# Where three weight matrices are split into parts: a decoder layer on one core

## The chip, the cores and the metric

One core of a Trainium2 chip. The metric is the device time of one launch in microseconds; 3 runs of the kernel before were timed and one more execution was profiled.

## The reference, cut to what matters

```python
x = x + self_attention(layernorm(x))
x = x + cross_attention(ctx_1024, layernorm(x))      # the stage of this change
x = x + feed_forward(layernorm(x))

def cross_attention(inputs, latent):                 # x: 16 x 224 x 512, inputs: 16 x 750 x 512
    q = rmsnorm((latent @ wq.T).reshape(B, S_q, 16, 64), q_norm_w)
    k = rmsnorm((inputs @ wk.T).reshape(B, S_kv, 4, 64), k_norm_w)
    v = (inputs @ wv.T).reshape(B, S_kv, 4, 64)
    attn = softmax(q @ k)                            # 4 query heads to each key head
    return (attn @ v) @ wo.T
```

All of it is float32.

## The kernel before

Float32 matrix products are made of three passes. Each operand is split into a high part, rounded to the type that TensorE (PE) multiplies fast, and a low part, the rest. `split_matmul` (lines 75 to 77) adds high x high, high x low and low x high. ScalarE (ACT) makes a high part by a copy into that type; VectorE (DVE) or GpSimd (POOL) makes the low part by a subtraction.

The four stages run one after the other: `self_attention`, `query_projection`, `cross_attention`, `feed_forward`. Each is a block, in which every engine has its own program, and the engines wait for each other by semaphores. A block ends when all its engines have, and the set of semaphores it used is then cleared in a short block of its own.

Weights are split by `split_weights` (line 108), in a block of its own: SP loads raw pieces into a ring of four buffers (line 124), ACT makes the high parts (line 130), DVE the low ones (line 136). `query_projection` calls it for wq (four pieces of 128x1024), `cross_attention` for wkv and wo (four and eight pieces of 128x512); the stage's own block begins when that one has ended.

`query_projection` works in 28 steps on tiles of 128 rows of x. PE's step t is project(t,0), turn(t+1), project(t,1): two halves of 12 matmuls of 512 columns each, with the four transpositions of the next x tile between them. `steps` runs two steps ahead of a loop over two steps, and two behind it. In ACT's step the order is: guess of the layernorm's root for tile t+1 (Ln and Exp, lines 857 and 858), copy and square of project(t,0) (lines 881, 882), high part of x tile t+1 (line 869), guess of the query norm's roots for t-1 (lines 863, 864), copy and square of project(t,1). DVE's step: variance(t+1) (lines 907 to 909), normalise(t+1), which refines the root by `refine_root` (lines 103 to 105) and scales x (line 914), mean_square(t-1) (line 924), the low part of x (line 919), refine(t-1) of the query roots (lines 929 to 931). POOL multiplies the projected rows by the roots (line 961) and stores them to `qn` (line 964). SP loads x tile t+1 in step t (line 814).

`cross_attention` begins with a front: SP loads four small norm weights (line 1214), context tiles 0 and 1 (line 1180), q in 16 transfers (line 1187), context tiles 2 and on. Buffers for context tiles are two. DVE's `constants()` sets ones, q_max and k_max (lines 1525 to 1528), eye4, own_tile and k_weight (1529 to 1532). For each of the six context tiles of a batch: ACT makes the high part (line 1360), POOL the low part (line 1551), PE projects keys and values, ACT copies them (line 1367) and makes the high part of tile n+2, POOL squares the keys (line 1557) once DVE's mean_squares (line 1445) has read the square before. A loop over the batches then takes up most of the stage.

Of the kernel before, what the change touches and what calls it, by code (L numbers as in the profile page):

```python
# [17 lines left out]
P = 128  # L18
# [737 lines left out]
def query_projection(nc, ident, x1, wq_t, qn, q_out, TILES=NT):  # L756
# [5 lines left out]
    with semaphores(nc) as new_semaphore, ExitStack() as ctx:  # L762
# [10 lines left out]
        split_weights(nc, "q_w", [(wq_t[:, k, :], wq[0][:, k, :], wq[1][:, k, :]) for k in range(KD)])  # L773
# [19 lines left out]
        own_dve, own_act = sem("own_dve"), sem("own_act")  # L793

        def steps(eng, front0, step, last, restart=lambda: None):

            front0()
            step(0, 0, True, False)
            step(1, 1, True, True)
            with eng.Fori(0, (TILES - 4) // 2) as j:  # L800
                restart()
                for u in range(2):
                    step(2 * j + 2 + u, u, True, True)
            step(TILES - 2, 0, True, True)
            step(TILES - 1, 1, False, True)
            last()
# [4 lines left out]
        def _(sp):  # L811
# [15 lines left out]
        def _(pe):  # L827
# [7 lines left out]
            def project(t, par, n):  # L835
                pe.wait_ge(xt_low, t + 1)
# [15 lines left out]
        def _(act):  # L852
# [31 lines left out]
            def step(t, par, front, back):  # L884
                if front:
                    root_guess(t + 1)
                copy_raw(t, par, 0)
                if front:
                    high(t + 1, 1 - par)
                if back:  # L890
                    q_root_guess(t - 1, 1 - par)
                copy_raw(t, par, 1)

            def front0():
                root_guess(0)
                high(0, 0)
# [5 lines left out]
        def _(dve):  # L902
# [53 lines left out]
        def _(pool):  # L956
# [9 lines left out]
            def step(t, par, front, back):  # L966
                if back:
                    scale(t - 1, 1 - par)

            steps(pool, lambda: None, step, lambda: scale(TILES - 1, (TILES - 1) % 2))  # L970
# [9 lines left out]
def cross_attention(nc, ident, ctx_t, qn, x1, wkv_t, wo_t, norm_w, x2, NB=BATCH):  # L980
# [14 lines left out]
    with semaphores(nc) as new_semaphore, ExitStack() as ctx:  # L995
# [6 lines left out]
        def sem(name):  # L1002
# [4 lines left out]
        wkv = pair("wkv", [P, KD, 2 * KVW])  # L1007
        wo = pair("wo", [P, NWO, D])
# [168 lines left out]
        def _(sp):  # L1177
# [260 lines left out]
        def _(dve):  # L1438
            own = Own(dve, own_dve)

            def mean_squares(b, n):
                dve.wait_ge(square_done, at(b, CT, n + 1))
                if n == 0:
                    wait(dve, root_done, at(b - 1, 1, 1))
                dve.tensor_reduce(mean_sq[:, n * KVH:(n + 1) * KVH], square[:, :, :], AX.X, ALU.add).then_inc(mean_done, 1)
# [76 lines left out]

            def constants():
# [24 lines left out]
        def _(pool):  # L1548
# [5 lines left out]
            def squares(b, n):  # L1554
# [3 lines left out]
                if n + 2 < CT:  # L1558
# [937 lines left out]
def build(nc, t):  # L2496
# [8 lines left out]
    with nc.sbuf_tensor("ident", [P, P], F32) as ident, semaphores(nc) as lasting:  # L2505
# [3 lines left out]
        query_projection(nc, eye, x1, t["wq_t"], qn, q_out)  # L2509
        cross_attention(nc, eye, t["ctx_t"], qn, x1, t["wkv_t"], t["cross_wo_t"], (t["q_norm_w"], t["k_norm_w"]), x2)  # L2510
# [34 lines left out]
```

## Time and profile before

| | us |
|---|---|
| median of 3 runs | 3635.81 |
| fastest of 3 runs | 3633.17 |
| profiled execution | 3633.43 |
| its span, first to last instruction | 3631.8 |

The profiled execution's time lies 1.6 us above its span. Times in the rows below count from the start of the span. In a timeline each row is: start, duration, engine, line, operation, output and inputs, and in brackets how long the engine stood idle before it and what ended that. SPq, POOL and so on are the queues that issue DMAs; their rows show the issue, not the transfer.

### The profile page before, as it was taken

To read this page: it belongs to the slowest core of one execution; us is meant where nothing else is said; L and a number is where in the kernel's file an instruction comes from. 1 tells how busy PE (TensorE), PEld (TensorE's weight loads), DVE (VectorE), ACT (ScalarE), POOL (GpSimd) and SP (SyncE) were. 2 spreads that over 40 slices of the span, in tenths; PEclk is the share of its full clock that TensorE was granted. 3 is DMA by queue.
4 is the path that set the end of the run, shared out by engine and by line. 5 is a ranking of instruction groups with operands and counts; after the bars stand their busy time and mean duration, and the time that the engine had idled before them with its cause. 6 is when DMAs were issued, how large, how long until landed. Compare 5 with 4: busy or idle time off the path is not lost. (4 is left out here: it accounts for less than half of the span.)

```text
span 3631.8 us, 57783 instructions
## 1 busy us (share of the span) xinstructions
PE 3158.3 (87%) x17440; PEld 2311.0 (64%) x17440; DVE 2460.2 (68%) x4323; ACT 1942.6 (53%) x4463; POOL 1304.6 (36%) x1170
## 2 busy tenths in 40 slices
PE   6999999889489999999999999999955999990699
PEld 4777777567366666666666666666534888780487
DVE  7888888567466666666666666666757665776653
ACT  4677777545344455444455554445434335777763
POOL 3333333223255555555555555555531110000000
PEclk9999999889799999999999999999977999995799
DMA  1111111033311111111111111111034455879674
GB/s 62 42 31 31 31 31 41 26 116 127 98 44 40 45 43 34 42 34 47 39 45 45 32 42 34 47 39 45 18 129 157 142 173 176 281 279 356 244 257 156
DMA packets 286100, 336.09 MB, mean 93 GB/s; under 512 B 137616, under 2 KB 162192, under 8 KB 284304
## 3 DMA queue, kind: packets, MB, share of 16 engines
q1 hardware_dynamic: 281072, 313.58, 27.6%
q0 software_dynamic: 4896, 20.97, 1.5%
q8 instruction: 55, 0.90, 0.1%
q14 instruction: 77, 0.63, 0.1%
HBM read 221.22 MB, written 113.25 MB: 92 GB/s over the span
## 5 line engine op out<-in xcount | busy, mean ns | idle before, releaser
L1570 POOL TENSOR_TENSOR b_summed<-b_summed,b_expo 125x448 f32<-125x448 f32 x512 | 606.2, 1184 | 391.2 <-ACT b_expo L1396 368.2
L1484 DVE TENSOR_REDUCE b_neg_max<-b_max 112x1 fp32r<-112x750 f32 x512 | 480.1, 938 | 386.1 <-PE b_max L1287 384.1
L1396 ACT ACTIVATE b_expo<-b_score 125x448 f32<-125x448 f32 x768 | 405.1, 542 | 524.6 <-PE b_score L1307 512.6
L1287 PE MATMUL b_max<-b_k_split,b_q_twice 128*112 128x512 f32 (+1 forms) x1024 | 299.7, 374 | 78.0 <-DVE b_neg_max L1484 77.7
L1321 PE MATMUL b_pv<-b_expo,b_v 125*64 125x224 f32 x3072 | 349.1, 363 | 0.0
L1307 PE MATMUL b_score<-b_q_twice,b_k_split 128*125 128x448 f32 x768 | 296.7, 386 | 28.7 <-ACT b_expo L1396 28.6
L711 POOL TENSOR_TENSOR a_prob<-a_prob,a_inv_total 112x448 f32<-112x448 f32 (+1 forms) x128 | 164.8, 1309 | 348.6 <-DVE a_inv_total L637 348.6
L1287 PEld LDWEIGHTS b_max<-b_k_split,b_q_twice 128*112 128x112 f32 x1024 | 146.8, 176 | 222.2 <-DVE b_neg_max L1484 152.4
L1307 PE MATMUL b_score<-b_q_max,b_k_max 128*125 128x448 f32 x768 | 281.5, 367 | 0.0
L1321 PEld LDWEIGHTS b_pv<-b_expo,b_v 125*64 125x64 f32 x3072 | 198.7, 137 | 114.9 <-issue 51.7
L75 PE MATMUL d_prod<-f_wd_high,f_d_ot_high 128*128 128x512 f32 x336 | 132.9, 396 | 123.5 <-DVE f_d_ot_low L2444 123.5
L498 ACT ACTIVATE a_prob<-a_prob,a_neg_max 112x112 f32<-112x112 f32 (+1 forms) x512 | 215.2, 427 | 3.6 <-DVE a_inv_total L637 1.9
L75 PE MATMUL b_piece<-b_wkv_high,b_cpair_high 128*125 128x512 f32 x384 | 154.8, 403 | 40.2 <-POOL b_cpair_low L1551 37.9
L1367 ACT ACTIVATE b_kv<-b_piece 125x512 f32<-125x512 f32 x96 | 57.4, 598 | 246.4 <-PE b_piece L77 246.4
L1307 PEld LDWEIGHTS b_score<-b_q_twice,b_k_split 128*125 128x125 f32 x768 | 143.1, 186 | 69.4 <-ACT b_expo L1396 40.6
L1570 POOL TENSOR_TENSOR b_summed<-b_expo 125x448 f32<-125x448 f32 x128 | 148.1, 1157 | 107.7 <-ACT b_expo L1396 107.6
L1989 ACT ACTIVATE f_g_out<-g_prod 128x512 f32<-128x512 f32 x156 | 92.8, 595 | 165.3 <-PE g_prod L77 164.6
L75 PE MATMUL a_shared<-a_wqkv_high,a_xnt_high 128*112 128x512 f32 x384 | 159.2, 415 | 16.6 <-DVE a_wqkv_low L646 9.4
L1489 DVE TENSOR_TENSOR b_q_max<-b_piece,b_own_tile 4x448 fp32r<-4x448 f32 x128 | 78.2, 611 | 137.3 <-PE b_piece L1294 135.3
L1557 POOL TENSOR_TENSOR b_square<-b_kv 125x256 f32<-125x256 f32 x96 | 59.0, 614 | 269.9 <-ACT b_kv L1367 156.6
L75 PEld LDWEIGHTS d_prod<-f_wd_high,f_d_ot_high 128*128 128x128 f32 x336 | 63.4, 189 | 141.5 <-issue 121.0
L77 PE MATMUL a_shared<-a_wqkv_low,a_xnt_high 128*112 128x512 f32 x384 | 152.7, 398 | 0.0
(314 smaller groups left out, 8626.3 us busy)
## 6 DMA issues: line engine op xcount, KB each, us to landing
b_q<-qn SPq DMA_DIRECT2D x512, 56.0 KB, 2.0
b_craw<-in_ctx_t_dram SPq DMA_DIRECT2D x96, 250.0 KB, 2.8
gate<-f_g_out SPq DMA_DIRECT2D x84, 256.0 KB, 2.0
f_g_in<-gate SPq DMA_DIRECT2D x42, 512.0 KB, 4.2
up<-f_g_out SPq DMA_DIRECT2D x72, 256.0 KB, 2.4
f_o_u<-up SPq DMA_DIRECT2D x36, 512.0 KB, 8.6
f_d_p<-gated SPq DMA_DIRECT2D x72, 256.0 KB, 4.4
f_d_u<-up SPq DMA_DIRECT2D x72, 256.0 KB, 4.6
```

Of the source, the lines that this page charges most:

```text
L75: pe.matmul(out, sh, mh, start=start, stop=False)
L77: return pe.matmul(out, sh, ml, start=False, stop=stop)
L498: act.activation(prob[g][:, h, c], prob[g][:, h, c], ACT.Exp, bias=neg_max[:, q, h:h + 1], scale=SCALE, accum_out=total[:, q, h:h + 1]).th ...
L711: pool.tensor_tensor(pr[:, :, c0:c1], pr[:, :, c0:c1], inv_total[:, q, :, None].broadcast_to([TQ, GH, c1 - c0]), ALU.mult).then_inc(prob_d ...
L1287: m = pe.matmul(max_bank[0:TQ, c0:c1], q_twice[:, h, q * TQ:(q + 1) * TQ], k_split[:, j, c0:c1], start=True, stop=True)
L1307: m = pe.matmul(bank, keys[:, j, cols], queries[:, 2 * u:2 * u + 2, :].rearrange("p h t -> p (h t)"), start=i == 0, stop=i == 1)
L1321: m = pe.matmul(pv_bank[u % 2][h * XD:(h + 1) * XD, 0:SEQ], v[:, t, j, :], expo[place(u, t)][:, h * SEQ:(h + 1) * SEQ], start=t == 0, stop ...
L1396: act.activation(expo[place(u, t)][:, :], score_bank[t % 2][0:CW, 0:2 * SEQ], ACT.Exp).then_inc(exp_done, 1)
L1484: dve.tensor_reduce(neg_max[:, s:s + 1], max_bank[0:TQ, 0:CTX], AX.X, ALU.max, negate=True).then_inc(max_done, 1)
L1489: dve.tensor_tensor(q_max[0:4, 2 * u:2 * u + 2, :].rearrange("p h t -> p (h t)"), piece_bank[BANK[("x", u)]][0:4, 0:2 * SEQ], own_tile[:, ...
L1570: pool.tensor_tensor(summed[u % 2][:, :], first_[:, :], second[:, :], ALU.add).then_inc(summed_done, 1)
L1989: act.activation(out_of(n), prod_bank[n % 4][:, :], ACT.Copy).then_inc(copied, 1)
```

## The change

The wq pieces are no longer split in a block of their own. The projection's block loads x tile 0, then four raw pieces; ACT makes the high parts, with the high part of x tile 0 behind the first; DVE makes the low parts of pieces 0 and 2, POOL those of 1 and 3. PE waits for all four before project(0,0). wkv and wo are loaded by twelve transfers that SP issues in step 0 of the projection, behind x tile 1. In each of steps 0 to 3 ACT makes three of the high parts, at three places of its step, and POOL three of the low parts behind its multiply. `steps` takes four steps out in front of the loop in place of two. The layernorm's root in the projection is refined by three tensor_scalar instructions with the root as a per-partition factor. In cross-attention the context tiles 0 and 1 are loaded ahead of the norm weights, and for the first batch DVE makes the low parts of the context tiles in place of POOL: tiles 0 and 1 ahead of the first memset, 2 and 3 ahead of that of k_max, 4 and 5 in mean_squares of tiles 1 and 2.

```diff
 def query_projection(...):
-        split_weights(nc, "q_w", [(wq_t[:, k, :], wq[0][:, k, :], wq[1][:, k, :]) for k in range(KD)])
+        wq_raw = sb("wq_raw", [P, KD, NWQ])
+        later_raw = sb("later_raw", [P, len(later), HALF])
+        PER_STEP = len(later) // 4
...
+        def later_jobs(t):
+            if not isinstance(t, int) or t >= 4:
+                return []
+            return range(t * PER_STEP, (t + 1) * PER_STEP)
...
             step(0, 0, True, False)
-            step(1, 1, True, True)
-            with eng.Fori(0, (TILES - 4) // 2) as j:
+            for t in range(1, 4):
+                step(t, t % 2, True, True)
+            with eng.Fori(0, (TILES - 6) // 2) as j:
...
                 if front:
                     load(t + 1, 1 - par)
-            steps(sp, lambda: load(0, 0), step, lambda: None)
+                if isinstance(t, int) and t == 0:
+                    for i, (src, hi, lo) in enumerate(later):
+                        sp.dma_start(later_raw[:, i, :], src).then_inc(later_in[i], 16)
+
+            def front0():
+                load(0, 0)
+                for k in range(KD):
+                    sp.dma_start(wq_raw[:, k, :], wq_t[:, k, :]).then_inc(w_in[k], 16)
...
             def project(t, par, n):
+                if isinstance(t, int) and t == 0:
+                    pe.wait_ge(w_low, KD)
...
                 copy_raw(t, par, 0)
+                later_highs(t, 0)
                 if front:
                     high(t + 1, 1 - par)
                 if back:
                     q_root_guess(t - 1, 1 - par)
+                later_highs(t, 1)
                 copy_raw(t, par, 1)
+                later_highs(t, 2)
+
+            def later_highs(t, n):
+                for i in later_jobs(t)[n:n + 1]:
+                    src, hi, lo = later[i]
+                    act.wait_ge(later_in[i], 16)
+                    act.activation(hi, later_raw[:, i, :], ACT.Copy).then_inc(later_high, 1)
             def front0():
                 root_guess(0)
-                high(0, 0)
+                for k in range(KD):
+                    act.wait_ge(w_in[k], 16)
+                    act.activation(wq[0][:, k, :], wq_raw[:, k, :], ACT.Copy).then_inc(w_high, 1)
+                    if k == 0:
+                        high(0, 0)
...
-                refine_root(dve, own, root[:, :], var[:, :], newton[:, :])
+                own.done(dve.tensor_scalar(newton[:, :], var[:, :], root[:, 0:1], root[:, 0:1], ALU.mult, ALU.mult))
+                own.done(dve.tensor_scalar(newton[:, :], newton[:, :], -0.5, 1.5, ALU.mult, ALU.add))
+                own.done(dve.tensor_scalar(root[:, :], newton[:, :], root[:, 0:1], None, ALU.mult))
...
                 normalise(0, 0)
-                low(0, 0)
+                for k in range(0, KD, 2):
+                    dve.wait_ge(w_high, k + 1)
+                    dve.tensor_tensor(wq[1][:, k, :], wq_raw[:, k, :], bits(wq[0][:, k, :]), ALU.subtract).then_inc(w_low, 1)
+                    if k == 0:
+                        low(0, 0)
...
                 if back:
                     scale(t - 1, 1 - par)
+                for i in later_jobs(t):
+                    src, hi, lo = later[i]
+                    pool.wait_ge(later_high, i + 1)
+                    pool.tensor_tensor(lo, later_raw[:, i, :], bits(hi), ALU.subtract).then_inc(later_low, 1)
+
+            def front0():
+                for k in range(1, KD, 2):
+                    pool.wait_ge(w_high, k + 1)
+                    pool.tensor_tensor(wq[1][:, k, :], wq_raw[:, k, :], bits(wq[0][:, k, :]), ALU.subtract).then_inc(w_low, 1)
 def cross_attention(...):
-        split_weights(nc, "b_w", [(wkv_t[:, k, :], wkv[0][:, k, :], wkv[1][:, k, :]) for k in range(KD)]
-                      + [(wo_t[:, k, :], wo[0][:, k, :], wo[1][:, k, :]) for k in range(NWO)])
...
             def front0():
+                for n in range(2):
+                    load_ctx(0, n)
                 for half in range(2):
                     for i, w in enumerate(norm_w):
                         sp.dma_start(weights[half * XD:(half + 1) * XD, i:i + 1], ...).then_inc(w_in, 16)
-                for n in range(2):
-                    load_ctx(0, n)
...
             def mean_squares(b, n):
                 dve.wait_ge(square_done, at(b, CT, n + 1))
                 if n == 0:
                     wait(dve, root_done, at(b - 1, 1, 1))
+                if isinstance(b, int) and b == 0 and 0 < n < 3:
+                    low_ctx(0, n + 3)
...
             def constants():
+                for n in range(2):
+                    low_ctx(0, n)
                 dve.memset(ones[:, :], 1.0)
                 dve.memset(bits(q_max[0:XD, :, :]), 0.0)
+                for n in range(2, 4):
+                    low_ctx(0, n)
                 own.done(dve.memset(bits(k_max[0:XD, :, :]), 0.0))
...
             def squares(b, n):
-                if n + 2 < CT:
+                if n + 2 < CT and not (isinstance(b, int) and b == 0):
                     low_ctx(b, n + 2)
...
-            def front0():
-                for n in range(2):
-                    low_ctx(0, n)
-                first(do)
-            steps(pool, front0, slot, lambda: add_exponentials(NB - 1, U - 1, CT - 1))
+            steps(pool, lambda: first(do), slot, lambda: add_exponentials(NB - 1, U - 1, CT - 1))
```

## Rows read from the trace of the kernel before

**Rows 1.** The page, part 1: busy us (share of the span) x instructions.
```profile
PE 3158.3 (87%) x17440; PEld 2311.0 (64%) x17440; DVE 2460.2 (68%) x4323; ACT 1942.6 (53%) x4463; POOL 1304.6 (36%) x1170
```

**Rows 2.** Timeline of PE: start us, us, engine line op, xcount [idle before <-releaser].
```profile
742.49 1.12 PE L832 MATMUL q_turn<-ident,q_x 128*128 128x128 f32 x4 [20.62 <-DVE q_x L914]
745.02 0.80 PE L75 MATMUL q_proj<-q_wq_high,q_xnt_high 128*128 128x512 f32 x1 [1.41 <-DVE q_xnt_low L919]
...
972.84 0.46 PE L75 MATMUL b_piece<-b_wkv_high,b_cpair_high 128*125 128x512 f32 x1 [0.78 <-ACT b_kv L1367]
```

**Rows 3.** Timeline of SP: DMA issues.
```profile
726.55 1.80 SPq L124 DMA_DIRECT2D q_w_raw<-in_wq_t_dram  x4
737.10 50.70 SPq L814 DMA_DIRECT2D q_x<-x  x10
...
931.87 1.76 SPq L124 DMA_DIRECT2D b_w_raw<-in_wkv_t_dram  x4
...
948.81 0.56 SPq L1214 DMA_DIRECT2D b_weights<-in_q_norm_w_dram  x1
...
960.42 6.89 SPq L1180 DMA_DIRECT2D b_craw<-in_ctx_t_dram  x4
```

**Rows 4.** Windows by stretch: busy us of each engine, granted clock, DMA share.
```profile
core 0: us, PE busy (x) PEld busy (x) DVE busy (x) ACT busy (x) POOL busy (x), PEclk, DMA share, GB/s
931.80:948.80 17.00, 0.00 (x0) 0.00 (x0) 8.03 (x12) 7.52 (x12) 0.00 (x0) 0.50 0.60 185
```

**Rows 5.** Tiles q_w_raw and b_w_raw: duration ns min/median/max, first and last start.
```profile
L130 ACT ACTIVATE q_wq_high<-q_w_raw x4: 1057/1058/1059, 730.4 to 734.2; 128x1024 fp32r<-128x1024 f32 x4
L136 DVE TENSOR_TENSOR q_wq_low<-q_w_raw,q_wq_high x4: 1224/1225/1226, 731.5 to 735.3; 128x1024 fp32r<-128x1024 f32 x4
...
L130 ACT ACTIVATE b_wo_high<-b_w_raw x8: 631/631/632, 939.0 to 946.9; 128x512 fp32r<-128x512 f32 x8
```

**Rows 6.** Timeline of ACT.
```profile
734.18 1.06 ACT L130 ACTIVATE q_wq_high<-q_w_raw 128x1024 fp32r<-128x1024 f32 x1 [0.17 <-DMA q_w_raw<-in_wq_t_dram]
...
963.21 0.62 ACT L1360 ACTIVATE b_cpair_high<-b_craw 128x500 fp32r<-128x500 f32 x1 [1.89 <-DMA b_craw<-in_ctx_t_dram]
...
964.22 0.61 ACT L1360 ACTIVATE b_cpair_high<-b_craw 128x500 fp32r<-128x500 f32 x1
```

**Rows 7.** Tile b_cpair_low, 950 to 985 us.
```profile
L1551 POOL TENSOR_TENSOR b_cpair_low<-b_craw,b_cpair_high x6: 1234/1272/4521, 954.7 to 973.3; 128x500 fp32r<-128x500 f32 x6
```

**Rows 8.** Timelines of POOL and DVE at two places, and tile q_newton.
```profile
771.17 1.90 POOL L961 TENSOR_TENSOR q_qout<-q_raw,q_q_root 128x1024 f32<-128x1024 f32 x1 [3.14 <-DVE q_q_root L931]
772.71 0.38 DVE L103 TENSOR_TENSOR q_newton<-q_root 128x1 f32<-128x1 f32 x1 [0.51 <-ACT q_root L858]
...
789.77 1.90 POOL L961 TENSOR_TENSOR q_qout<-q_raw,q_q_root 128x1024 f32<-128x1024 f32 x1 [3.04 <-DVE q_q_root L931]
790.48 0.15 DVE L909 TENSOR_SCALAR q_var<-q_moments 128x1 f32<-128x1 f32 x1
...
L103 DVE TENSOR_TENSOR q_newton<-q_root x28: 159/168/376, 741.3 to 909.4; 128x1 f32<-128x1 f32 x28
```

**Rows 9.** Timelines of ACT, DVE and PE in one step of the projection.
```profile
797.27 0.20 ACT L857 ACTIVATE q_root<-q_var 128x1 f32<-128x1 f32 x1
798.35 0.55 DVE L914 TENSOR_SCALAR q_x<-q_x,q_moments,q_root 128x512 f32<-128x512 f32 x1
799.02 0.65 PE L832 MATMUL q_turn<-ident,q_x 128*128 128x128 f32 x4
```

**Rows 10.** Timeline of DVE at the front of cross-attention.
```profile
949.70 3.04 DVE L1526 MEMSET b_q_max<- 64x3584 f32 x1 [0.69 <-issue]
...
959.29 1.43 DVE L1530 COPY b_own_tile<-ident 4x448 f32<-4x448 f32 x1
960.65 0.14 DVE L1532 TENSOR_TENSOR b_k_weight<-b_weights 128x1 f32<-128x1 f32 x1
```

**Rows 11.** Timelines of DVE and POOL: the mean and the square of context tiles.
```profile
977.21 0.42 DVE L1445 TENSOR_REDUCE b_mean_sq<-b_square 125x4 f32<-125x256 f32 x1 [3.37 <-POOL b_square L1557]
...
980.36 0.61 POOL L1557 TENSOR_TENSOR b_square<-b_kv 125x256 f32<-125x256 f32 x1 [3.18 <-ACT b_kv L1367]
```

More of the change, by code:

```diff
@@ L753, with query_projection @@
 NT = BATCH * SEQ // P
-def query_projection(nc, ident, x1, wq_t, qn, q_out, TILES=NT):
+def query_projection(nc, ident, x1, wq_t, later, qn, q_out, TILES=NT):
     NWQ = XH * XD
@@ L793, in query_projection @@
         own_dve, own_act = sem("own_dve"), sem("own_act")
+        w_in = [sem(f"w_in{k}") for k in range(KD)]
+        w_high, w_low = sem("w_high"), sem("w_low")
+        later_in = [sem(f"later_in{i}") for i in range(len(later))]
+        later_high, later_low = sem("later_high"), sem("later_low")
+        def later_jobs(t):
+            if not isinstance(t, int) or t >= 4:
+                return []
+            return range(t * PER_STEP, (t + 1) * PER_STEP)
         def steps(eng, front0, step, last, restart=lambda: None):
@@ L798, in steps @@
             step(0, 0, True, False)
-            step(1, 1, True, True)
-            with eng.Fori(0, (TILES - 4) // 2) as j:
+            for t in range(1, 4):
+                step(t, t % 2, True, True)
+            with eng.Fori(0, (TILES - 6) // 2) as j:
                 restart()
                 for u in range(2):
-                    step(2 * j + 2 + u, u, True, True)
+                    step(2 * j + 4 + u, u, True, True)
             step(TILES - 2, 0, True, True)
@@ L818, in step @@
                     load(t + 1, 1 - par)
-            steps(sp, lambda: load(0, 0), step, lambda: None)
+                if isinstance(t, int) and t == 0:
[5 more added lines that the diff above has]
+                    sp.dma_start(wq_raw[:, k, :], wq_t[:, k, :]).then_inc(w_in[k], 16)
+            steps(sp, front0, step, lambda: None)
         def half(t):
@@ L968, in step @@
                     scale(t - 1, 1 - par)
-            steps(pool, lambda: None, step, lambda: scale(TILES - 1, (TILES - 1) % 2))
+                for i in later_jobs(t):
[6 more added lines that the diff above has]
+                    pool.tensor_tensor(wq[1][:, k, :], wq_raw[:, k, :], bits(wq[0][:, k, :]), ALU.subtract).then_inc(w_low, 1)
+            steps(pool, front0, step, lambda: scale(TILES - 1, (TILES - 1) % 2))
             for par in range(2):
@@ L977, with cross_attention @@
 KVW = KVH * XD
-def cross_attention(nc, ident, ctx_t, qn, x1, wkv_t, wo_t, norm_w, x2, NB=BATCH):
+def cross_attention(nc, ident, ctx_t, qn, x1, wkv, wo, norm_w, x2, NB=BATCH):
     q_v = qn.rearrange("b (q p) (h d) -> b p q h d", p=TQ, d=XD)
@@ L2508, in build, with pair @@
         self_attention(nc, eye, t["x"], t["wqkv_t"], t["self_wo_t"], t["theta_base"], t["log_xi"], t["pi_gate"], t["e_gate"], x1)
-        query_projection(nc, eye, x1, t["wq_t"], qn, q_out)
-        cross_attention(nc, eye, t["ctx_t"], qn, x1, t["wkv_t"], t["cross_wo_t"], (t["q_norm_w"], t["k_norm_w"]), x2)
+        with ExitStack() as ctx:
+            def pair(name, shape):
+                return [ctx.enter_context(nc.sbuf_tensor(f"b_{name}_{part}", shape, F32R)) for part in ("high", "low")]
+            wkv, wo = pair("wkv", [P, KD, 2 * KVW]), pair("wo", [P, 2 * XG, D])
+            later = ([(t["wkv_t"][:, k, :], wkv[0][:, k, :], wkv[1][:, k, :]) for k in range(KD)]
+                     + [(t["cross_wo_t"][:, k, :], wo[0][:, k, :], wo[1][:, k, :]) for k in range(2 * XG)])
+            query_projection(nc, eye, x1, t["wq_t"], later, qn, q_out)
+            cross_attention(nc, eye, t["ctx_t"], qn, x1, wkv, wo, (t["q_norm_w"], t["k_norm_w"]), x2)
         feed_forward(nc, eye, x2, t["w_gate"], t["w_up"], t["w_down"], xn, wd, g_dram, u_dram, p_dram, t["out"])
```

6 lines of the change are left out of this document (4 added, 2 removed).

## The prediction

> **What bounds the kernel now.** I read the page first: TensorE (PE) is busy for 87% of the span [rows 1]. So time can be won only where PE stands still. The windows by stretch and the PE timeline then show two such places around the query projection. The first: PE's first transposition of the projection comes after 20.62 us of idle time and its first projection matmul at 745.02 [rows 2]. The weight split comes first (SP issues its loads at 726.55), and only when its block has ended, at 737.10, does SP ask for the first tile of x [rows 3]. The reader is to see two serial chains, weights and then x, though neither needs the other. The second: between 931.80 and 948.80 PE has nothing at all, while ACT and DVE work 7.52 and 8.03 us on the twelve 128x512 pieces of wkv and wo [rows 4]. Cross-attention's own first DMA follows at 948.81, 16.94 us after the split's first at 931.87 [rows 3].
>
> **Edit 1, query weights beside the first tile.** Everything is counted from 726.55, where the block now begins. x is asked for first. From x's issue to the first transposition took 742.49 - 737.10 = 5.39 us [rows 2, 3], so PE transposes at 731.9 and, at 1.1 us as before, is done at 733.1. ACT then makes the x tile's high part until 733.9; high parts of wq cost 1.06 us each [rows 5]. The first is made earlier, and the other three follow: 733.9 + 3 x 1.06 = 737.0. Their loads are not late: the last of wq was there at 734.18 [rows 6], and one x load in front adds well under 1 us.
>
> The low parts: DVE takes pieces 0 and 2 (1.22 us each [rows 5]), POOL pieces 1 and 3. No POOL row has this form; its 128x500 subtraction takes 1.27 [rows 7], so 2.5 us (low end 1.90, the 128x1024 multiply [rows 8]). POOL can start piece 1 at 734.9. Do both engines run at once? DVE's two-input instruction at 772.71 took 0.38 us instead of its median 0.17 and ended at 773.09, just when POOL's, begun at 771.17, ended (773.07) [rows 8]. So I let them take turns: 734.9 + 2.5 + 1.2 + 2.5 = 741.1, and project(0,0), which now waits for all four, begins at 741.2. Before it was 745.02: **gain 3.8 us**. Run at once they give 739.9 (gain 5.1); if x lands a little late behind its rivals for the queue, the gain is 3.
>
> **Edit 2, later weights beside steps 0 to 3.** Twelve loads of 256 KB move onto SP between the loads of tiles 1 and 2. Tile 2 is not needed until a step later, and 3 MB behind 2 MB of wq are in well before PE's step 0 has run: I cost them at nothing (if that cover is gone, tile 2's load waits behind 3 MB, some 7 us; wq's 2 MB came in under 8 us [rows 3, 6]). ACT gets three copies of 0.63 us per step [rows 5]. Nine steps lie between the turns of 742.49 and 799.02, so a step is 6.28 us [rows 2, 9]. The step's loop is nearly closed: ACT's root guess at 797.27 releases DVE, whose normalised tile begun at 798.35 and 0.55 long releases PE's turn at 799.02 with nothing to spare [rows 9]. The third copy stands just in front of the next root guess, with the roots, the normalisation and the turn queued behind it: 0.55 us for each of the four steps, 2.2 us. The other two delay the high part of the next x tile, whose low part PE needs only after project(t,1), nearly half a step; I cost them at nothing (uncovered: up to 0.6 us a step).
>
> POOL gets three subtractions, 3 x 1.27 = 3.8 us, beside its 1.90 multiply [rows 7, 8] and a DMA issue: about 7 us in a 6.28 us step. It falls behind by about 1 us a step, and no one waits for its results that soon. But DVE's query-root refinement (lines 929 to 931: two SBUF inputs each, the form of line 103 that waited) now meets POOL's subtractions in steps 2, 3 and 4, where before POOL waited for it and could not collide. What waits behind it: the next variance, then the root guess, then the turn. One wait is at most one subtraction, 1.27 us; about 0.95 of it would reach PE after what slack the variance has: 3 x 0.95 = 2.8 us. **Cost of edit 2's stay in the steps: 5.0 us.** Bounds: 2 (ACT alone) and 8 (two waits instead of one in each of the three steps, 2 + 3 x 2).
>
> **Edit 3, roots by per-partition factors.** Three instructions give way to three. Line 103 took 0.38 where it met POOL and 0.17 in the median; a one-element tensor_scalar with constants took 0.15 at 790.48 in the midst of a POOL multiply that ran from 789.77 to 791.67 [rows 8]. So this edit keeps steps 1 to 4 from a further wait, and in the other steps is worth nearly nothing. I cost it at 0 (bounds: minus 0.6, plus 4 if these forms wait too, a rival below).
>
> **Edit 4, the removed split before cross-attention.** It takes 948.81 - 931.87 = **16.94 us** with it [rows 3]. Now what is late next, counted from that block's first DMA. Context tiles 0 and 1 come earlier (the four small weight loads step behind them), and so does PE's first matmul. But tiles 2 and 3 are still issued behind 16 loads of q, at 960.42 - 948.81 = 11.6 us [rows 3]; so ACT's high parts of 2 and 3 start at 963.21 - 948.81 = 14.4 and a little over 15.4 (say 15.5) and last 0.61 [rows 6]. DVE makes those low parts now, and they stand in its `constants()` in front of the k_max memsets: low 3 is done at 15.5 + 0.61 + 0.7 = 16.8 us. Then come two memsets, the eye, own_tile and k_weight. Before, from the end of the q_max memset (949.70 + 3.04) to the end of k_weight (960.65 + 0.14) they took 8.05 us [rows 10]. 1.1 of this I take off, because own_tile's copy took 1.43 while a POOL subtraction ran and that is gone. So DVE is free at 23.8. What is queued behind: mean_squares(0,0), 0.42; POOL's square of tile 1, 0.61 [rows 11]; then DVE's low part of context tile 4, 0.7 (twelve of that size took 8.03 [rows 4]); with hand-overs (0.1 each) 26.0. Tile 4's projection on PE began at 972.84 - 948.81 = 24.0 before [rows 2], so it is 2.0 later within the block. Tiles 2 and 3 on PE, from 15.8 and 3.8 each, end at 23.4 and don't bind; 2.6 us are left there even if PE's clock falls in its longer wait for tile 2. From then on the chain is as before. **Net gain 16.94 - 2.0 = 14.9 us.** Bounds: 17.5 (tile 4 not held back, low part on DVE instead of POOL 0.6 faster) and 11 (also tile 5's low part, one square and one mean later, binds, and cold matmuls behind it).
>
> **Sum.** 3.8 - 5.0 + 0 + 14.9 = 13.7 us. The profiled execution took 3633.43, so 3619.7. The median of the three runs shown is 3635.81 and the fastest 3633.17, so the profiled run stands 2.4 below the median; I add that to the upper end only.
>
> **The rivals.**
> (a) DVE and POOL hardly hinder each other (one-off waits, not a queue): 5.1 - 2.0 + 16 = 19, 3614.5. For it: line 103's median of 0.17 beside a shortest of 0.16 [rows 8]. Against: 0.38 and its end at POOL's end.
> (b) Cross-attention's prologue gives back more, since DVE is now in series with context tiles, constants, squares and means: 3.8 - 5.0 + 9 = 8, 3625.5. For it: POOL and DVE hand each other the squares one by one. Against: from tile 5 on, PE's 3.8 us a tile exceed that exchange.
> (c) The new root instructions wait for POOL as well: up to 1.27 in each of steps 1 to 4, some 4 us net: 3623.7. For it speaks no row; against it the 0.15 us one inside POOL's multiply. The Trainium skill (SBUF — State Buffer, "Who interferes with whom") says that tensor_scalar can enter a mode with two ports, and that whichever of it and GpSimd's instruction issues first then blocks the other fully; by this rule (c) would hold, while the trace so far does not agree for one element.
> (d) Slower: the three refinements at lines 929 to 931 each wait for another subtraction, 3.8 us, and with ACT's 0.55 cost 4.4 a step over five steps: 22 against 18.7 gained, 3636.7. It decides from 18.7/5 = 3.7 us a step. Against: POOL has only three subtractions a step and itself waits for the refinement in between.
> (e) The split's time reappears whole as other waits: 3633. Against: PE was idle in it throughout [rows 4].
>
> **How the numbers follow.** Forecast 0.55 (own range 3615 to 3625), (a) 0.18, (b) 0.12, (c) 0.10, (d) 0.03, (e) 0.02. The range takes in (a) to (c) with their bounds: 3611 to 3628. All cases except remote ones lie within 2% (73 us, about what a measurement of this kernel can tell from no change): faster 0.01, same 0.97, slower 0.02.
>
> **What would show it.** project(0,0) some 14.7 us after the block's first load; turns of steps 0 to 5 farther apart than 6.28, together by 5; line 929 longer than 0.17 in steps 2 to 4; cross-attention's first DMA one block end after the projection, and tile 4's projection 26 us behind it, waiting for DVE. Wrong it is if the turns keep their distance, or if tile 4 waits for its copy as before.

## The result, and the profile after

| | before | after |
|---|---|---|
| median of 20 runs each, us | 3634.22 | 3627.73 |
| span of the profiled execution, us | 3631.8 | 3627.3 |

The ratio is 0.9985, with a 95% interval of 0.9978 to 0.9992: 3 to 8 us less, where the forecast was 13.7 less. The median lies just inside the forecast's range (3611 to 3628) and 8 us above its point. One of the 20 runs before took 4748.68, the others 3629.0 to 3635.9.

The stretch that the change touches can be cut into four stages at rows of the timelines: from the projection block's first load to project(0,0); from the first turn in the steps to the sixth; from there to the last, the 27th; from cross-attention's first DMA (before: the first load of the split in front of it) to ACT's copy of context tile 5.

| us | before | after | difference | forecast |
|---|---|---|---|---|
| first load to project(0,0) | 18.47 | 14.09 | -4.4 | -3.8 |
| turn 1 to turn 6 | 31.05 | 44.70 | +13.65 | +5.0 |
| turn 6 to turn 27 | 130.38 | 134.16 | +3.8 | 0 |
| cross-attention's first DMA to copy of tile 5 | 47.82 | 32.79 | -15.0 | -14.9 |
| whole stretch, first load to copy of tile 5 | 253.14 | 251.80 | -1.3 | -13.7 |

Of the rest of the stretch, project(0,0) to the first turn is 0.6 us longer, and from the last turn to cross-attention's first DMA it is 21.18 us both times. So both removed splits gave what they should, and the steps took nearly all of it back. First two neighbouring turns of the kernel before:

```profile
755.33 0.66 PE L832 MATMUL q_turn<-ident,q_x 128*128 128x128 f32 x4
761.54 0.65 PE L832 MATMUL q_turn<-ident,q_x 128*128 128x128 f32 x4
```

Then the timelines of SP and PE after: the two blocks' first loads, project(0,0), the turns, and cross-attention's context tiles 0, 2, 3 and 4 on PE.

```profile
725.08 0.35 SPq L827 DMA_DIRECT2D q_x<-x  x1
...
944.09 0.81 SPq L1226 DMA_DIRECT2D b_craw<-in_ctx_t_dram  x2
...
739.17 0.79 PE L75 MATMUL q_proj<-q_wq_high,q_xnt_high 128*128 128x512 f32 x1 [7.34 <-POOL q_wq_low L1019]
...
750.80 0.66 PE L853 MATMUL q_turn<-ident,q_x 128*128 128x128 f32 x4 [0.55 <-DVE q_x L952]
...
760.86 1.12 PE L853 MATMUL q_turn<-ident,q_x 128*128 128x128 f32 x4 [3.79 <-DVE q_x L952]
...
770.85 1.11 PE L853 MATMUL q_turn<-ident,q_x 128*128 128x128 f32 x4 [2.28 <-DVE q_x L952]
...
780.90 0.96 PE L853 MATMUL q_turn<-ident,q_x 128*128 128x128 f32 x4 [2.22 <-DVE q_x L952]
...
788.75 0.66 PE L853 MATMUL q_turn<-ident,q_x 128*128 128x128 f32 x4
...
948.88 0.79 PE L75 MATMUL b_piece<-b_wkv_high,b_cpair_high 128*125 128x512 f32 x1 [16.91 <-DVE b_cpair_low L1573]
...
959.96 0.79 PE L75 MATMUL b_piece<-b_wkv_high,b_cpair_high 128*125 128x512 f32 x1 [3.93 <-DVE b_cpair_low L1573]
...
966.22 0.47 PE L75 MATMUL b_piece<-b_wkv_high,b_cpair_high 128*125 128x512 f32 x1 [0.78 <-ACT b_kv L1413]
...
970.02 0.47 PE L75 MATMUL b_piece<-b_wkv_high,b_cpair_high 128*125 128x512 f32 x1 [0.78 <-ACT b_kv L1413]
```

Before, turns stood 6.2 us apart and hardly waited. Now three of them wait 2.2 to 3.8 us for DVE's normalisation (line 952, which was 914), and stand 10 us apart. The timelines of DVE, POOL and ACT in that place say why:

```profile
756.27 0.27 DVE L949 TENSOR_SCALAR q_newton<-q_var,q_root 128x1 f32<-128x1 f32 x1 [1.66 <-ACT q_root L881]
756.58 0.15 DVE L950 TENSOR_SCALAR q_newton<-q_newton 128x1 f32<-128x1 f32 x1
756.77 0.21 DVE L951 TENSOR_SCALAR q_root<-q_newton,q_root 128x1 f32<-128x1 f32 x1
757.02 3.79 DVE L952 TENSOR_SCALAR q_x<-q_x,q_moments,q_root 128x512 f32<-128x512 f32 x1
...
767.77 0.27 DVE L949 TENSOR_SCALAR q_newton<-q_var,q_root 128x1 f32<-128x1 f32 x1 [2.93 <-ACT q_root L881]
...
768.27 0.21 DVE L951 TENSOR_SCALAR q_root<-q_newton,q_root 128x1 f32<-128x1 f32 x1
768.52 2.28 DVE L952 TENSOR_SCALAR q_x<-q_x,q_moments,q_root 128x512 f32<-128x512 f32 x1
...
773.24 0.17 DVE L967 TENSOR_TENSOR q_q_newton<-q_q_root 128x16 f32<-128x16 f32 x1
...
756.80 1.28 POOL L1014 TENSOR_TENSOR b_wkv_low<-q_later_raw,b_wkv_high 128x512 fp32r<-128x512 f32 x1
758.03 2.48 POOL L1014 TENSOR_TENSOR b_wo_low<-q_later_raw,b_wo_high 128x512 fp32r<-128x512 f32 x2
763.91 1.91 POOL L1003 TENSOR_TENSOR q_qout<-q_raw,q_q_root 128x1024 f32<-128x1024 f32 x1 [3.40 <-DVE q_q_root L969]
766.13 0.60 POOL L1006 DMA_DIRECT2D qn<-q_qout  x1 [0.31 <-POOL q_qout L1003]
766.75 3.75 POOL L1014 TENSOR_TENSOR b_wo_low<-q_later_raw,b_wo_high 128x512 fp32r<-128x512 f32 x3
773.90 1.90 POOL L1003 TENSOR_TENSOR q_qout<-q_raw,q_q_root 128x1024 f32<-128x1024 f32 x1 [3.40 <-DVE q_q_root L969]
...
772.00 0.60 ACT L892 ACTIVATE q_xnt_high<-q_turn 128x512 fp32r<-128x512 f32 x1 [1.79 <-PE q_turn L853]
```

The normalisation took 0.55 us before [rows 9]. At 757.02 it takes 3.79 and ends at 760.81, 0.30 after POOL's three subtractions (756.80 to 760.51); at 768.52 it takes 2.28 and ends at 770.80, 0.30 after the next three (766.75 to 770.50). The one-element instructions of the new root, just ahead of the second of these and in the midst of POOL's row, take 0.27, 0.15 and 0.21 (767.77 to 768.48), as everywhere in this kernel. The refinement of the query roots, where the prediction saw the collision, has 0.17.

Two more things are to be read here. First, the loop closes. From one POOL multiply (763.91) to the next (773.90) are 9.99 us: multiply, DMA issue, three subtractions to 770.50, the normalisation's end at 770.80, the turn at 770.85, ACT's high part at 772.00, DVE's low part and the three refinements at 773.24, and the multiply again. POOL can't fall behind, since its multiply waits for the refinement: the step grows instead. The turn is a link of this loop, and at the lower clock it takes 1.11 us in place of 0.66. Second, the windows between turns (the first line is the stretch with the wait of 3.79; from 780.90 on no subtraction is left):

```profile
750.80:760.86 10.06, 6.27 (x28) 4.82 (x29) 7.80 (x14) 5.91 (x15) 6.47 (x5) 0.99 0.23 78
760.86:770.85 9.99, 7.71 (x28) 6.02 (x29) 6.29 (x14) 4.94 (x12) 6.25 (x5) 0.84 0.25 80
...
780.90:788.75 7.85, 7.82 (x28) 6.06 (x29) 4.55 (x14) 2.29 (x7) 2.50 (x2) 0.78 0.23 84
788.75:795.11 6.36, 6.26 (x28) 4.82 (x29) 4.72 (x14) 3.27 (x9) 2.67 (x2) 1.00 0.20 64
```

Behind a wait of 2.2 to 3.8 us PE's granted clock falls to its lower level (1.2 GHz of 2.4) for part of the next stretch: 0.84, 0.83 and 0.78 on average. From 780.90 to 788.75 PE is busy all along and needs 7.85 us for what took 6.2 before, so a wait that is over costs another 1.6 us afterwards.

The five intervals are 6.75, 10.06, 9.99, 10.05 and 7.85, against 6.21 on average before: 0.54 + 3.85 + 3.78 + 3.84 + 1.64 = 13.65, the whole loss of the stage.

### The profile page after: what moved, and what is told of

Read it like the earlier page. It is cut to its first block and busy times, and to the rows that moved or that the text cites. A ratio compares the mean times of both kernels' runs of the same rounds, so it can differ in the third digit from the quotient of the medians.

```text
span 3627.3 us, 57697 instructions
## 1 busy us (share of the span) xinstructions
PE 3163.9 (87%) x17440; PEld 2314.6 (64%) x17440; DVE 2464.5 (68%) x4315; ACT 1937.2 (53%) x4463; POOL 1314.4 (36%) x1178
## 5 line engine op out<-in xcount | busy, mean ns | idle before, releaser
L76 PE MATMUL b_piece<-b_wkv_high,b_cpair_low 128*125 128x512 f32 x384 | 152.9, 398 | 0.0
```

What stands on the lines that cost most here:

```text
L76: pe.matmul(out, sl, mh, start=False, stop=False)
```

## The experiments

Theory A: POOL's subtractions hold DVE up, at the normalisation or wherever DVE happens to be, and for as long as POOL's row of them lasts. Rivals: ACT's copies in the steps (B), the new root instructions (C), cross-attention's front (D). All kernels start from the kernel after, except e4_query_only and e7_before_again, which start from the one before. Stages are those of the table above; a ratio is taken against runs of the kernel before made beside that kernel, so it is not quite the quotient of the medians shown.

| us | to project(0,0) | turns 1 to 6 | 6 to 27 | cross | whole stretch | median | ratio to before, 95% |
|---|---|---|---|---|---|---|---|
| before | 18.47 | 31.05 | 130.38 | 47.82 | 253.14 | 3634.22 | |
| after | 14.09 | 44.70 | 134.16 | 32.79 | 251.80 | 3627.73 | 0.9985 (0.9978 to 0.9992) |
| e1_old_root | 13.90 | 46.60 | 130.27 | 32.49 | 249.08 | 3626.10 | 0.9983 (0.9974 to 0.9992) |
| e2_gated | 14.10 | 36.65 | 133.61 | 32.49 | 242.53 | 3619.64 | 0.9959 (0.9945 to 0.9972) |
| e3_spread | 14.04 | 30.61 | 129.81 | 32.63 | 233.54 | 3613.41 | 0.9937 (0.9923 to 0.9950) |
| e4_query_only | 13.92 | 30.80 | 130.15 | 47.85 | 248.50 | 3626.67 | 0.9981 (0.9972 to 0.9990) |
| e5_dve_lows | 12.06 | 30.90 | 129.83 | 32.56 | 231.82 | 3612.76 | 0.9933 (0.9920 to 0.9947) |
| e6_front | 11.76 | 30.62 | 129.87 | 27.07 | 224.92 | 3605.00 | 0.9920 (0.9907 to 0.9934) |
| e7_before_again | 18.51 | 31.06 | 130.39 | 48.26 | 253.81 | 3636.9 (one run) | |
| e8_quarters | 14.12 | 37.61 | 133.22 | 33.17 | 244.59 | 3618.8 (one run) | |
| e9_late_lows | 13.95 | 32.73 | 129.56 | 32.87 | 235.57 | 3617.6 (one run) | |
| e10_no_gate | 14.00 | 37.19 | 141.19 | 32.58 | 250.75 | 3629.0 (one run) | |

**The root as before.** Edit 3 undone.

```diff
-own.done(dve.tensor_scalar(newton, var, root, root, ALU.mult, ALU.mult))   # and the two behind it
+refine_root(dve, own, root[:, :], var[:, :], newton[:, :])
```

> The changed kernel with the old root refinement (three instructions on tiles, lines 103 to 105). In the changed kernel's trace the turns 1 to 6 of the projection span 44.70 us (31.05 before) and turns 6 to 27 span 134.16 (130.38 before). Theory A (factors read per partition cost 0.15 us more a step, and it is the normalisation's 512-element tensor_scalar, not the refinement's form, that meets POOL's subtractions): turns 6 to 27 go back to 130.4, turns 1 to 6 stay at 43 to 45, with line 103 or the normalisation waiting 2 to 4 us in steps 1 to 3; some 3.8 us less than the changed kernel, 3624. Theory B (the new root form brought the waits about): turns 1 to 6 fall to 36 or less as well; 3614. Theory C (the slower loop has another cause, as the loop's new start): turns 6 to 27 stay at 134.

The loop went back from 134.16 to 130.27 us, and the first steps grew from 44.70 to 46.60, a little beyond the expected 43 to 45: now line 103 lasted 1.02, 3.98, 1.87 and 2.20 us in four steps, and the normalisation never waited (0.55). The longest:

```profile
754.77 3.98 DVE L103 TENSOR_TENSOR q_newton<-q_root 128x1 f32<-128x1 f32 x1 [1.94 <-ACT q_root L881]
```

So edit 3 frees the roots' refinement from POOL, and the wait moves a few instructions down. In the steps without subtractions its three instructions cost more than the old ones: 0.27, 0.15 and 0.21 against three of 0.16 to 0.17, about 0.15 us a step, and the 21 intervals of the loop grew by 0.18 each. In that loop the normalisation too takes up to 0.68 where it meets POOL's DMA issue (at 807.11, beside an issue from 806.97 to 807.56); before and here it has 0.55 in every step.

**Subtractions behind the normalisation.** POOL begins its three subtractions only when DVE has normalised.

```diff
 pool.wait_ge(later_high, i + 1)
+pool.wait_ge(norm_done, t + 3)
 pool.tensor_tensor(lo, later_raw[:, i, :], bits(hi), ALU.subtract)
```

> The changed kernel with POOL's subtractions of the later weights held back until the normalisation two tiles on has ended (one wait more in front of each). Theory A (the normalisation and POOL's back-to-back subtractions exclude each other): the normalisation takes 0.55 us in all steps, turns 1 to 6 span 33 to 37 us instead of 44.70, with up to 2 us a step now at the query roots' refinement; 8 to 11 us less than the changed kernel. Theory D (the three copies on ACT delay the turn): turns 1 to 6 stay at 43 to 45. Turns 6 to 27 stay at 134 by either.

44.70 fell to 36.65: 8 of the 13.65 us go with the normalisation's wait. The normalisation now takes 0.55 to 0.63 us in these steps. What is left are waits at the next places in DVE's order, the query roots' refinement (lines 967, 968) among them. PE's turns wait 0.55 to 1.17 us, and behind the longest of these rows PE stands another 1.34 us in front of a projection:

```profile
751.16 0.45 DVE L967 TENSOR_TENSOR q_q_newton<-q_q_root 128x16 f32<-128x16 f32 x1
751.64 1.21 DVE L968 SCALAR_TENSOR_TENSOR q_q_newton<-q_q_newton,q_mean_sq 128x16 f32<-128x16 f32 x1
...
757.04 3.05 DVE L963 TENSOR_SCALAR q_mean_sq<-q_mean_sq 128x16 f32<-128x16 f32 x1
```

**One subtraction a step, behind the normalisation, with the old root.** Twelve steps in place of four, one high part and one low part in each.

```diff
-PER_STEP = len(later) // 4
+PER_STEP = 1                                # steps 0 to 11, unrolled
+pool.wait_ge(norm_done, t + 3)
```

> One piece of the later weights in each of steps 0 to 11 in place of three in each of steps 0 to 3, the copy on ACT in front of the second copy of the projection only, POOL's subtraction held back until a normalisation has ended, and the old root refinement. Theory A: no step is longer than before, turns 1 to 6 span 31.1 to 32 us and turns 6 to 27 about 130.4; 16 to 18 us less than the changed kernel, about 3611. Theory D (ACT's copies delay the turn, wherever they stand): 0.5 us a step for twelve steps, turns 1 to 13 some 6 us longer than before.

The steps cost nothing: 30.61 and 129.81, no more than before. One window over five steps shows PE without a gap, at full clock:

```profile
746.00:776.00 30.00, 30.00 (x139) 23.79 (x138) 20.29 (x60) 18.66 (x48) 15.21 (x12) 1.00 0.29 97
```

**Query weights alone.** Edit 1 without edits 2, 3 and 4.

```diff
-later_raw = sb("later_raw", [P, len(later), HALF])   # no later weights in the steps
+split_weights(nc, "b_w", ...)                        # in cross-attention, as before
```

> Only the query weights' split inside the projection's block; wkv, wo, cross-attention's front and the root refinement as before. Theory A: project(0,0) begins 14.1 us after the block's first load (18.5 before, 14.09 with the whole change), turns 1 to 6 span 31.0, turns 6 to 27 130.4; 3.7 us less than before. Theory E (the low parts' exchange between DVE and POOL or the unrolled steps delay the following steps too): project(0,0) at 14.1 but turns 1 to 6 longer than 31.5; nothing gained.

The steps take 30.80 and 130.15, cross-attention's front 47.85 as before, and the whole stretch is 4.6 us shorter: edit 1 alone gives what it should, and all that was lost in the steps belongs to edits 2 and 3. (The edit is shown against the kernel after.) Its timed median, 3626.67, is no worse than that of the whole change, 3627.73.

**Low parts of wq on DVE alone** (otherwise e3_spread).

```diff
-for k in range(0, KD, 2):       # DVE, and POOL the others
+for k in range(KD):             # DVE all four, POOL none
```

> The kernel of e3_spread, and in the projection's front DVE makes all four low parts of wq where POOL made the second and the fourth. Theory (DVE and POOL take turns, and POOL's subtraction of this size took 2.84 us where DVE's takes 1.22): without POOL's two the low parts follow the high parts, the last about 1.3 us behind the last high part, and project(0,0) comes 12.1 us after the block's first load in place of 14.0; about 3611.5 us in all. Rival (the engines worked side by side and POOL's long instructions were only POOL's own pace): DVE's four in series end no earlier than POOL's second did, project(0,0) at 14 or later, 3613.4 or more.

project(0,0) comes at 12.06, 2.0 earlier. In the kernel after, DVE's second piece took 2.53 and POOL's two together 5.63, the first 2.35 and the second 3.33; here DVE's four take 1.22 to 1.23 each:

```profile
L1019 POOL TENSOR_TENSOR q_wq_low<-q_wq_raw,q_wq_high x2: 2350/2838/3327, 733.5 to 735.8; 128x1024 fp32r<-128x1024 f32 x2
733.48 5.63 POOL L1019 TENSOR_TENSOR q_wq_low<-q_wq_raw,q_wq_high 128x1024 fp32r<-128x1024 f32 x2 [28.19 <-ACT q_wq_high L930]
...
734.38 2.53 DVE L987 TENSOR_TENSOR q_wq_low<-q_wq_raw,q_wq_high 128x1024 fp32r<-128x1024 f32 x1 [1.20 <-ACT q_wq_high L930]
```

Those three are rows of the kernel after; the row of this kernel:

```profile
L983 DVE TENSOR_TENSOR q_wq_low<-q_wq_raw,q_wq_high x4: 1224/1226/1226, 730.2 to 735.6; 128x1024 fp32r<-128x1024 f32 x4
```

The rows after read as turns: DVE's second piece ends 1.08 us behind the end of POOL's first (735.83), and POOL's second takes 0.98 more than its first. POOL's own subtraction is slower as well, 2.35 against 1.22. Together the two engines were slower than DVE alone; how much of the 2.0 us is turns and how much is POOL's pace was not separated. The timed medians (3613.41 and 3612.76) are too near each other to show 2 us.

**Cross-attention's front in another order** (otherwise e5_dve_lows).

```diff
+load_q(0, 0)                    # then context 2 and 3, the other q loads, context 4 and 5
+for n in range(2, 4): load_ctx(0, n)
-for n in range(4): load_q(0, n)
+# DVE: memsets of k_max, eye, own_tile, k_weight between the means of tiles 0 to 3
```

> The kernel of e5_dve_lows, and cross-attention's front in another order: SP loads one q tile of the first q block, then context tiles 2 and 3, and the other q tiles and context tiles 4 and 5 behind them; DVE makes the low part of context tile 2 behind the memset of q_max, and spreads the memsets of k_max, the eye, own_tile and k_weight between the means of the first four context tiles. Theory (in the kernel after, PE waited 3.9 us for context tile 2, whose load stood behind sixteen q loads, and ran cold for two tiles): tile 2 follows tile 1 without a long wait, and the copy of tile 5 comes about 26 us after the first DMA of the block in place of 32.6; some 6 us less, about 3605. Rival (DVE's constants are late in any order): the copy stays at 30 us or later, less than 2.5 us gained.

PE's timeline, tiles 0, 2 and 3:

```profile
925.14 0.79 PE L75 MATMUL b_piece<-b_wkv_high,b_cpair_high 128*125 128x512 f32 x1 [16.12 <-DVE b_cpair_low L1568]
...
933.75 0.47 PE L75 MATMUL b_piece<-b_wkv_high,b_cpair_high 128*125 128x512 f32 x1 [0.78 <-ACT b_kv L1408]
...
937.55 0.47 PE L75 MATMUL b_piece<-b_wkv_high,b_cpair_high 128*125 128x512 f32 x1 [0.78 <-ACT b_kv L1408]
```

Tile 2 no longer waits 3.93 us and no tile behind it runs at the lower clock (0.47 against 0.79); from tile 2 on they come every 3.8 us. The copy of tile 5 comes at 27.07 in place of 32.56. SP's order and DVE's order changed together, so the share of each isn't shown. The median is 3605.0, the lowest of the study: 0.9920 of before (24 to 34 us less).

**The kernel before, once more.** No edit.

> The kernel before once more, for its stages. Stretches that the change does not touch came out differently in single profiles (the start of the projection's block 725.1 to 726.7 us with the same code in front of it, from the copy of context tile 5 to the end 2650.4 to 2652.6). If a single profile is sure to 2 us in such a stretch, the times here lie in the same bands: the block's start 723 to 727, b0 to copy of tile 5 253.1 within 0.5, the span 3628 to 3633. If the kernel before is really slower in an untouched stretch, its start of the block is 726.5 again and the rest 2652 or more.

The bands expected for a stretch that is sure to 2 us were all missed: the block starts at 727.61, the stretch is 253.81 and the span 3635.2. The other case is nearer: 727.61, and 2653.8 us behind the copy of tile 5 (2652.1 in the first profile; 2648.6 to 2654.8 in the changed kernels). Inside the changed stretch it agrees with the first profile within 0.7 us. Outside, two profiles of one kernel differ by 2.7 us in what lies around the stretch. The block's first load stands at 726.55 and 727.61 in the two of before, and at 721.97 to 726.67 in the ten of the changed kernels, 724.3 on average.

**Subtractions in quarters.** The kernel after, each subtraction cut in four.

```diff
-pool.tensor_tensor(lo, later_raw[:, i, :], bits(hi), ALU.subtract)
+for c in range(4):              # 128x128 each
+    pool.tensor_tensor(lo[:, c*h:(c+1)*h], later_raw[:, i, c*h:(c+1)*h], bits(hi)[:, c*h:(c+1)*h], ALU.subtract)
```

> The kernel after, and each of POOL's twelve subtractions of the later weights is made as four of a quarter of the columns, which follow each other without a wait in between. If DVE's normalisation of 128x512 waits for the one instruction that POOL is in, its durations in steps 1, 2 and 3 fall from 3.79, 2.28 and 2.15 us to about 0.9 (0.55 and one quarter). If it waits for all that POOL has queued without a stop, they stay at 2 to 4 us, or grow by what four smaller instructions take longer than one.

The normalisation fell to 0.55 and 0.62, but the shorter steps moved it out of the way in most of them, so the question is answered only by what DVE met instead:

```profile
754.70 0.62 DVE L952 TENSOR_SCALAR q_x<-q_x,q_moments,q_root 128x512 f32<-128x512 f32 x1
...
757.82 0.38 DVE L968 SCALAR_TENSOR_TENSOR q_q_newton<-q_q_newton,q_mean_sq 128x16 f32<-128x16 f32 x1
...
763.30 4.01 DVE L963 TENSOR_SCALAR q_mean_sq<-q_mean_sq 128x16 f32<-128x16 f32 x1
...
754.50 1.98 POOL L1016 TENSOR_TENSOR b_wkv_low<-q_later_raw,b_wkv_high 128x128 fp32r<-128x128 f32 x4
...
762.64 5.05 POOL L1016 TENSOR_TENSOR b_wo_low<-q_later_raw,b_wo_high 128x128 fp32r<-128x128 f32 x12
```

At 763.30 a small instruction waited through nearly all of twelve quarters; at 757.82 another slipped in after one (POOL was in quarters from 754.50 to 759.85); at 754.70 the normalisation was hardly held at all. Neither "one instruction" nor "the whole row" holds every time.

**ACT's copies alone.** The kernel of e1_old_root with POOL's low parts one a step in steps 4 to 15.

```diff
-for i in later_jobs(t):                     # POOL
+for i in range(t - 4, t - 3) if 4 <= t < 16 else []:
+    pool.wait_ge(norm_done, t + 3)
```

> The kernel of e1_old_root with ACT's twelve high parts where they were, three in each of steps 0 to 3, and POOL's twelve low parts one a step in steps 4 to 15, each behind DVE's normalisation of that step. So steps 0 to 3 hold ACT's copies and none of POOL's subtractions, and the five intervals from the first turn to the sixth give the price of ACT's copies alone (46.6 us in e1_old_root, 30.6 in e3_spread, 31.0 before). As predicted, 0.55 us for each of the four steps: 33.2. If ACT's copies find room in its step: 30.6 to 31.2. If ACT's copies made most of the loss: over 40.

32.73 against 30.61 in e3_spread and 31.05 before: ACT's three copies a step cost 1.7 to 2.1 us in all. Four of the five intervals are 6.6 to 6.7, with a wait of 0.38 or 0.39 in front of each turn. Against e1_old_root (46.60) only POOL's subtractions have moved, into later unrolled steps, so with the old root these alone cost 13.9 us there:

```profile
752.19 0.66 PE L853 MATMUL q_turn<-ident,q_x 128*128 128x128 f32 x4 [0.38 <-DVE q_x L950]
...
758.85 0.66 PE L853 MATMUL q_turn<-ident,q_x 128*128 128x128 f32 x4 [0.39 <-DVE q_x L950]
```

**One subtraction a step, unguarded.** e3_spread without its wait.

```diff
-pool.wait_ge(norm_done, t + 3)
```

> The kernel of e3_spread without the wait of POOL's subtraction for DVE's normalisation: still one subtraction a step in steps 0 to 11, but it starts as soon as POOL is free. If the loss in the kernel after comes from chains of three subtractions, one alone costs little: the five intervals from the first turn to the sixth stay under 33 us and the later ones within 2 us of e3_spread's 129.8 in all. If a single subtraction that stands unguarded costs about its own 1.28 us in every step, they come to 35 to 37.

37.19 and 141.19, together 18 us more than with the wait; the first just above the expected 35 to 37. Turns stand 7.78 apart in place of 6.13, for a subtraction of 1.3 us. The rows of one step, of PE, DVE and POOL, and its window:

```profile
772.12 0.66 PE L853 MATMUL q_turn<-ident,q_x 128*128 128x128 f32 x4 [1.50 <-DVE q_x L948]
...
769.30 1.79 DVE L103 TENSOR_TENSOR q_newton<-q_root 128x1 f32<-128x1 f32 x1 [1.42 <-ACT q_root L881]
...
769.15 0.60 POOL L1002 DMA_DIRECT2D qn<-q_qout  x1 [0.30 <-POOL q_qout L999]
769.77 1.30 POOL L1010 TENSOR_TENSOR b_wkv_low<-q_later_raw,b_wkv_high 128x512 fp32r<-128x512 f32 x1
...
764.34:772.12 7.78, 6.27 (x29) 4.83 (x29) 6.03 (x14) 4.02 (x10) 3.80 (x3) 1.00 0.27 101
```

DVE's one-element instruction began at 769.30, ahead of the subtraction by the profile (spans on POOL are rough), and ended with it at 771.09. The DMA issue beside which it began isn't the cause: in e9_late_lows line 103 began at 764.32 within such an issue (764.12 to 764.72), with no subtraction behind it, and took 0.16. So a single subtraction costs a step more than its own length, when nothing keeps it away from DVE's chain. These waits of 1.5 us left the granted clock at 1.00.

## Why the prediction missed

**Edit 1 held.** It said 3.8 us and project(0,0) 14.7 after the first load; it was 4.4 and 14.09. That POOL and DVE take turns was right. The sum had 2.5 + 1.2 + 2.5 = 6.2 us for POOL's piece, DVE's and POOL's; all three took 5.63, and that is the 0.6 us gained beyond the forecast. What the sum left out is that DVE alone would be 2.0 us faster (e5_dve_lows).

**Edit 2 failed, in its second term.** The first term, 2.2 us for ACT's third copy in front of the root guess, is near what e9_late_lows measured (1.7 to 2.1). The second, "One wait is at most one subtraction, 1.27 us; about 0.95 of it would reach PE", came to 2.8 and was 13.65 less ACT's part, 11.5 to 12. This is the step that failed, and three things in it were wrong. The place: the refinement of the query roots was never hit in the kernel after, because POOL's multiply waits for that refinement. What POOL does behind the multiply meets what DVE does next, which is the next tile's root and normalisation, and the turn hangs directly on these. The length: the wait ran to the end of POOL's row of subtractions, 2.2 to 3.8 us, and even a single subtraction cost 1.65 a step in e10_no_gate. The consequence: "It falls behind by about 1 us a step, and no one waits for its results that soon" overlooked that the wait closes a loop through POOL, DVE, PE and ACT, which then sets the step at 10 us. PE's clock adds to it: 0.45 us in each of two turns inside the loop (1.12 and 1.11 for 0.66), and 1.6 us in the interval behind the last wait. The bound of 8 us for the stay in the steps came from the same rule and fell with it.

**Edit 3 failed.** Costed at 0 with an upper bound of 4, it cost 3.8 in the loop and took the waits of line 103 in the steps only to hand them, 1.9 us smaller in all, to the normalisation. The row that was used, 0.15 for a one-element tensor_scalar with constants, holds for the second of the three; with factors read per partition they take 0.21 and 0.27. The 3.8 lies just inside the upper bound, but for a reason that the bound didn't have: these forms don't wait, they are longer.

**Edit 4 held in size, not in what releases.** 14.9 was said and 15.0 measured; DVE was free of constants at 23.8 and tile 4's projection began at 25.93 after the first DMA, where 23.8 and 26.0 were said. The timeline of DVE has the end of the constants and the low part of tile 4:

```profile
967.72 0.14 DVE L1589 TENSOR_TENSOR b_k_weight<-b_weights 128x1 f32<-128x1 f32 x1
...
969.11 0.68 DVE L1573 TENSOR_TENSOR b_cpair_low<-b_craw,b_cpair_high 128x500 fp32r<-128x500 f32 x1 [0.80 <-POOL b_square L1614]
```

But that projection waited for ACT's copy (969.28 to 969.88) and not for DVE, whose low part was there at 969.79, 0.1 us earlier. Tile 2 had waited 3.93 us and then ran wholly at the lower clock (0.63 a matmul behind the first where tile 3 has 0.39; 0.56 granted over this stretch), 6.26 us to tile 3 in place of the 3.8 that were counted: 2.5 of the 2.6 us of slack that the prediction left were used up. So the two chains ended nearly together, and that the size came out is in part luck.

**The rivals.** (a) and (e) didn't occur. The time of (b), 3625.5, lies nearest to the result, but by chance: cross-attention gave back no more than was forecast. That the median lies inside the range is luck too: the changed stretch alone, 1.3 us shorter, would give 3632, outside it. (c) comes nearest in its mechanism, at half the price (4 us net where 8.65 more than forecast were lost in the steps) and at the wrong instructions: the one-element forms took 0.27, 0.15 and 0.21 in the midst of POOL's row (767.77 to 768.48), while a tensor_scalar of 128x512 waited 3.79 and one of 128x16 waited 3.05. (d) had a loss of the right kind, 4.4 a step over five steps where 3.8 was lost in three, but at another line. The Trainium skill (SBUF — State Buffer, "Who interferes with whom") says that tensor_scalar can enter a mode with two ports, in which whichever of it and GpSimd's instruction issues first blocks the other fully, and that a DVE instruction with two inputs in SBUF contends with a GpSimd instruction that reads there. For the normalisation in the kernel after (3.79, 2.28) and for line 103 in e1_old_root (3.98) the traces agree; for the one-element tensor_scalar (0.15 to 0.27) they don't, and for the 0.62 amid quarters neither, and there the measurement decides. The prediction quoted that rule for the new instructions and didn't put the old tensor_scalar, the normalisation, to the same test.

**What stays open.** The timed gain (3 to 8 us) is larger than the 1.3 to 2.0 us that the stretch shows against the two profiles of before. In all seven timed kernels the middle of the interval lies above the stretch's gain, by 0.5 to 4 us, though only here does the whole interval. The rest lies in stages whose code is the same: the block's first load comes 2.8 us earlier on average in the changed kernels, but single profiles of them scatter by 4.7 us. Whether that is chance wasn't settled. Nor is it settled when DVE gets in between two of POOL's instructions and when it waits for them all.

## What to carry to other kernels

Before work is put on POOL beside a DVE chain on which PE hangs, list every DVE instruction that can meet it, the old ones too, and plan with a wait as long as POOL's row of work, not one instruction (the waits here were of either length); then place the work by a wait behind the critical DVE instruction, one piece a step. With the old root, the same twelve subtractions cost about 14 us as three a step, 18 as one unguarded a step, and nothing as one a step behind the normalisation. Where low parts must be done soon, DVE alone can be faster than DVE and POOL together.

## What the runs showed of the chip that was not expected

- A one-element DVE instruction of two inputs took 1.79 us, to the end of a subtraction of 1.30 that began after it by the profile (e10_no_gate).
- A tensor_scalar on one element passed through POOL's subtractions untouched (0.15 to 0.27, kernel after); one on 16 elements a partition took 3.05 and 4.01 (e2_gated, e8_quarters), one on 512 took 3.79 (kernel after).
- A one-element tensor_scalar took 0.15 with constants, 0.21 with one factor read per partition and 0.27 with two.
- Waits of PE of 1.5 us a step left the granted clock at 1.00 (e10_no_gate); behind waits of 2.1 to 4.2 us it averaged 0.76 to 0.84 over the next step (kernel after, e1_old_root).
